# POOL's order at the beginning of a layer: unit 0's power and product before the folds of units 1 and 2

### What does this kernel compute?

```python
def l2norm(t):
    return t / jnp.maximum(jnp.linalg.norm(t, axis=-1, keepdims=True), 1e-12)

def attn_layer(x, Wqkv, qs, ksc, Wo):
    qkv = x @ Wqkv
    q, k, v = jnp.split(qkv, 3, -1)
    ...
    q = l2norm(q) * qs
    k = l2norm(k) * ksc
    ...
    q = q * cos * scale + rotate_half(q) * sin * scale
    k = k * cos * inv + rotate_half(k) * sin * inv
    out = local_attention(q, k, v)
    ...
for i in range(DEPTH):      # DEPTH = 6
    x = attn_layer(shift_tokens(x), ...) + x
    x = ffn_layer(shift_tokens(x), ...) + x
```

### Which lines change?

On POOL, floor, power and product of unit 0 come directly after its fold, and then the folds of units 1 and 2 stand together ahead of floor, power and product of unit 1. On VectorE, the sum of squares of unit 1 stands behind the rotary products and sum of unit 1, no longer between its first and second rotary product.

```diff
@@ POOL, in the loop over layers
                 fold_squares(0, 0)
-                for u in range(2):
-                    fold_squares(u + 1, (u + 1) % 2)
-                    inverse_norms(u, u)
-                    normalise(u, u, first=True)
+                inverse_norms(0, 0)
+                normalise(0, 0, first=True)
+                fold_squares(1, 1)
+                fold_squares(2, 0)
+                inverse_norms(1, 1)
+                normalise(1, 1, first=True)
                 with pool.Fori(1, TILES - 1) as t:
@@ VectorE, in the loop over layers
                 split_x(l, 1, 1)
                 rotated(l, 1, 1, src=RB)
-                sum_squares(l, 1, 1, first=True)
                 direct(l, 1, src=RB)
                 add_products(l, 1, 1, first=True, src=RB)
+                sum_squares(l, 1, 1, first=True)
                 rotated(l, 2, 0)
```

### What did one profiled run look like?

The page is one execution under the profiler, slowest core; times in us unless marked ns, Lnnn a source line. Parts: engine busy times, 40 slices in busy tenths (PEclk is TensorE's granted clock), DMA queues, the critical chain, the costliest instruction groups (busy, mean ns, idle before and its releaser), DMA issues.

```text
span 3613.2 us, 120006 instructions
## 1 busy us (share of the span) xinstructions
PE 3330.2 (92%) x45756; PEld 2744.2 (76%) x45756; DVE 3073.7 (85%) x4962; ACT 1975.1 (55%) x3753; POOL 2762.8 (76%) x1952
## 2 busy tenths in 40 slices
PE   4776899999999999999999999999999998999997
PEld 3565688887788887788887788887788887788886
DVE  4887799996899996899996899996899996899996
ACT  1333565664556654565664556654565654556653
POOL 2333888885888885888884888884888884888883
PEclk8877899999999999999999999999999999999999
DMA  1000000000000000000000000000000001000001
GB/s 41 8 7 28 12 12 10 7 10 28 12 11 10 8 9 28 13 10 11 7 9 28 15 8 10 7 10 29 15 8 10 7 10 35 9 7 10 9 8 51
DMA packets 149009, 52.26 MB, mean 14 GB/s; under 512 B 124860, under 2 KB 147264, under 8 KB 148032
## 3 DMA queue, kind: packets, MB, share of 16 engines
q1 hardware_dynamic: 148928, 51.03, 5.6%
HBM read 23.85 MB, written 2.10 MB: 7 GB/s over the span
## 4 chain that ended last, share of the span: by engine, by line
PE 57%; ACT 15%; DVE 13%; issue 9%; POOL 4%; DVEq 1%; POOLq 0%; SPq 0%; ACTq 0%; DMA 0%
PE banks L649 36%; PE banks L785 10%; PE banks L774 7%; DVE t L1121 6%; ACT prob L560 6%; ACT sq L556 5%; ACT sq L552 2%; PE banks L703 1%; DVE x_l L1028 1%; PE banks L747 1%; POOL frs L466 1%; DVE x_p L1227 1%; DVE x_nm L1015 1%; ACT x_qm L614 1%; PE banks L899 1%
## 5 line engine op out<-in xcount | busy, mean ns | idle before, releaser
L432 POOL TENSOR_TENSOR rinv<-rinv,neghalf 128x16 f32<-128x16 f32 x384 | 1124.0, 2927 | 32.0
L442 POOL TENSOR_TENSOR qk<-t,rinv 128x1024 f32<-128x1024 f32 x384 | 732.0, 1906 | 30.1
L552 ACT ACTIVATE sq<-banks 128x512 f32<-128x512 f32 x385 | 231.3, 601 | 945.0 <-PE banks L649 944.6
L424 POOL TENSOR_TENSOR sq<-sq 128x512 f32<-128x512 f32 x384 | 493.8, 1286 | 286.1 <-ACT sq L556 286.1
L649 PE MATMUL banks<-wqkv_hi,xs_hi 128*128 128x512 f32 (+1 forms) x1538 | 594.6, 387 | 19.1 <-POOL wqkv_lo L409 4.2
L649 PE MATMUL banks<-wqkv_hi,xs_lo 128*128 128x512 f32 (+1 forms) x1538 | 524.6, 341 | 0.0
L649 PE MATMUL banks<-wqkv_lo,xs_hi 128*128 128x512 f32 (+1 forms) x1538 | 523.8, 341 | 0.0
L1106 DVE TENSOR_TENSOR t<-banks,tab 128x1024 f32<-128x1024 f32 x385 | 467.9, 1215 | 20.1 <-ACT sq L556 20.1
L1112 DVE TENSOR_TENSOR banks<-banks,tab 128x1024 f32<-128x1024 f32 x384 | 473.3, 1233 | 12.6
L1121 DVE TENSOR_TENSOR t<-banks,t 128x1024 f32<-128x1024 f32 x384 | 467.9, 1219 | 1.0
L785 PE MATMUL banks<-ident,qk 128*128 128x128 f32 x3072 | 441.9, 282 | 23.2 <-POOL qk L442 23.2
(11 more groups left out here) (122 smaller groups left out, 6264.2 us busy)
## 6 DMA issues: line engine op xcount, KB each, us to landing
wcur<-in_L_ffn_Wqkv_dram SPq DMA_DIRECT2D x7, 1536.0 KB, 6.4
xc<-xf SPq DMA_DIRECT2D x193, 32.0 KB
xc<-xf SPq DMA_DIRECT2D x386, 15.8 KB
wide<-xf SPq DMA_DIRECT2D x48, 128.0 KB
wide<-xf SPq DMA_DIRECT2D x96, 63.0 KB
wcur<-in_L_ffn_Wo_dram SPq DMA_DIRECT2D x7, 512.0 KB, 7.7
xr<-in_x_dram SPq DMA_DIRECT2D x4, 512.0 KB, 6.4
ctxs<-in_ctx_dram SPq DMA_DIRECT2D x32, 64.0 KB, 1.7
```

Source lines behind the costliest of these rows:

```text
L424: pool.tensor_tensor(sq[:, k, :, :, 0:DH // 2], sq[:, k, :, :, 0:DH // 2], sq[:, k, :, :, DH // 2:DH], ALU.add).then_inc(S("a_fold"), 1)
L432: pool.tensor_tensor(rinv[:, k, :, :], rinv[:, k, :, :], neghalf[:, :].rearrange("p (a b) -> p a b", a=2), ALU.pow).then_inc(S("a_rinv"), 1)
L442: pool.tensor_tensor(qk[:, k, :, :, :], t1[:, k, :, :, :], rinv[:, k, :, :].unsqueeze(3).to_broadcast([P, 2, HH, DH]), ALU.mult).then_inc( ...
L552: act.activation(sq[:, k, 0, :, :], src[:, 0, :].rearrange("p (h d) -> p h d", d=DH), ACT.Square).then_inc(S("a_sq_q"), 1)
```

### How fast was the old version?

| what | before |
|---|---|
| time, median of 3 runs (lowest to highest) | 3615.62 us (3615.39 to 3615.98) |
| time of the profiled execution; its span | 3615.1 us; 3613.2 us |
| busy: TensorE, VectorE, POOL, ScalarE | 92%, 85%, 76%, 55% |
| POOL power of the norms, one | 2927 ns |
| POOL product, one; POOL fold, one | 1906 ns; 1286 ns |
| granted TensorE clock, mean | 0.971 |
| chain that ended last: TensorE, ScalarE, VectorE, issue, POOL | 57%, 15%, 13%, 9%, 4% |

### Faster or slower?

Run time stayed within half a per cent, down by 0.32%.

| | before | after |
|---|---|---|
| time, median of 7 runs | 3615.47 us (3613.4 to 3615.98) | 3603.13 us (3602.3 to 3604.98) |
| ratio to before, 95% interval | | 0.9968 [0.9956, 0.998] |
| span of the profiled execution | 3613.2 us | 3600.8 us |
| busy: TensorE, VectorE, POOL, ScalarE | 92%, 85%, 76%, 55% | 92%, 85%, 77%, 55% |
| chain that ended last: TensorE, VectorE, ScalarE, issue, POOL | 57%, 13%, 15%, 9%, 4% | 59%, 14%, 13%, 9%, 3% |

The change took 12.3 us off the median; by the ratio it is 0.32%. The next fence is the timeline of the kernel after at the beginning of its second layer, which starts 0.40 us earlier here than in the trace before (columns: start, us, engine, line, operation, count, idle before and its releaser). The lines of VectorE, ScalarE and TensorE have moved by two.

The account below looks back on a forecast made before the run. The prediction took POOL's wait to set the end of a layer's beginning, with the loop behind moving as a whole; six layers at 2.8 us give 16.8 us off 3615.47, so 3599 us, range 3594 to 3605.

Parts of the forecast that it names:

- The cause: Layer's beginning: POOL idles 5.18 us at unit 1's fold before unit 0's power; unit 0 could be transposed 4.8 us earlier.
- VectorE binds next: Layer's beginning: VectorE's third rotary sum still ends at about 922.7, the first row maximum following at once, not at 925.20.
- only 2.5 of the 4.8 us: Layer's beginning: of the 4.8 us earlier transposes of unit 0, 2.5 us remain, as VectorE's rotary chain does not move.
- strongest way to slower: Folds of units 1 and 2: if unit 0's product slips, VectorE stalls, about 1 us a layer, 3622 us; slower 0.02.
- six layers at 2.8 us: Beginnings of all six layers: each saves 2.8 us, 16.8 us in all.
- 2.3 to 3.0 us earlier: Squares of unit 3, which release the steady loop: they come this much earlier than 927.77 in a layer's beginning.
- end at 916.5, just in time: TensorE's value products at a layer's beginning: their end at 916.5 just allows transposing unit 0 from 916.45.
- up to 0.7 shorter: Projection of unit 3: runs up to 0.7 us shorter if the granted clock no longer falls to 0.50.
- The rival: Clock theory, set out with the experiments: removing TensorE's 4.73 us idle stretch and the low clock behind it pays; no chance given.

### Why was the prediction right in direction and range, and too high in its sum?

A layer's beginning is here the time from POOL's first fold (the first step of a unit's norms, on its squares) to that of unit 3, the fourth unit, behind which the loop runs.

**The cause was named rightly.** The main cause of the measured gain is POOL's order, together with VectorE's move. The floor and power that make unit 0's inverse norms no longer stand behind a fold that waits for ScalarE's squares of unit 1 (4.97 to 6.14 us of waiting in the second to sixth layers, 5.18 in the second): in the second layer the power begins at 911.16 us and not at 916.29, and TensorE's first transposes at 917.62 and not at 921.26. The beginnings of the second to sixth layers shrank from 105.27 to 96.01 us together, which is 9.26 of the 12.4 us between the two traces. The Trainium skill, "TensorE: Matmul & The Clock Gate", section "Architectural detail: the array is 16× 32×32, not 1× 128×128", calls GpSimd, which is POOL here, strict first in, first out for each of its Q7 cores; the trace agrees, as POOL stood still until 914.58 though the sum of squares of unit 0, for which the work behind the fold waits, had been on hand since 911.03.

**VectorE binds next, as forecast.** The forecast let only 2.5 of the 4.8 us by which unit 0 could be transposed earlier through, because VectorE's rotary sum of the third unit, unit 2, would not come earlier. The trace after shows that sum as what releases TensorE's projection of unit 3, after 2.48 us of idleness; the chain that ended last runs through it:

```profile
917.11 0.61 ACT sq L558
...
918.62 0.67 DVE ssq L1133
919.29 1.14 DVE t L1108
920.46 1.25 DVE banks L1114
921.80 1.24 DVE t L1123
923.08 2.93 PE banks L651 x6
```

Over the whole program TensorE's idle time ahead of the transposes fell by 21.3 us and that ahead of the projections rose by 15.3.

**Both halves are needed.** With POOL's order alone the kernel took 1.0007 of the time of before: in the third layer VectorE then waits 1.78 us for the fold of unit 1, and TensorE's wait moves to the projection, 5.03 us. With VectorE's move alone the ratio was 1.0000. The forecast did name this stall of VectorE as its strongest way to slower, should unit 0's product slip. With the sum of squares left at its early place VectorE waited for the fold in all six layers, 1.33 to 2.93 us, and with the whole change it still waited 0.41 us in the first.

**The term that failed: six layers at 2.8 us.** It was mis-sized twice. First, there are five such layers. In the first layer POOL had waited only 1.01 us, not 5.18, the later fold made VectorE wait 0.41 us, and the projection of unit 3, now behind 3.06 us of idleness, ran at a granted clock of 0.50 for 2.93 us and not at 0.99 for 1.67: that beginning became 1.30 us longer. The rows of one layer were carried over to one that begins otherwise. Second, the forecast had the squares of unit 3 come 2.3 to 3.0 us earlier, the upper part of it from a clock that would stay high. The five beginnings gained 1.85 us on average, and that of the second layer 1.31. The granted clock still falls to 0.50, which is 1.2 GHz, in each beginning, twice in every one of the five; in the second layer of the kernel before it fell once. The next fence is windows of the kernel after in its second layer.

```profile
912.40:915.80 3.40, 3.40 (x13) 2.92 (x12) 1.74 (x3) 1.47 (x3) 3.32 (x2) 0.50 0.20 38
915.80:922.60 6.80, 3.99 (x54) 3.14 (x52) 6.59 (x7) 3.21 (x6) 5.83 (x5) 1.00 0.28 68
922.60:926.00 3.40, 2.92 (x7) 1.89 (x8) 2.30 (x4) 1.12 (x2) 2.05 (x2) 0.50 0.00 0
```

The first of them delays the projection and so the squares of unit 1, which start VectorE's rotary chain: it begins at 914.95 where the earlier start of the layer would have given 914.10 (914.50 in the trace before, less 0.40). It delays the value products too, which the forecast had end at 916.5, just in time: the transposes behind them began at 917.62. The second is the projection of unit 3, whose products take 0.63 us each and not 0.40: it ran 2.93 us, where the forecast had it up to 0.7 shorter than the 2.63 of before. In beginnings that ran at the full clock throughout, reached by filling TensorE's idle stretches with transposes that nothing reads, the order was worth 2.41 us, from one beginning of each kernel. That this is near the forecast's 2.5 is in part luck: the squares of unit 3 came only 1.48 us earlier there, and the other 0.93 us is that POOL was free to fold them sooner, which the forecast did not count.

**That the total still lay in the range was luck.** The beginnings of layers account for 9.26 - 1.30 = 7.96 of the 12.4 us between the two traces; by these alone the time would have been about 3607.5 us, an estimate (3615.47 - 7.96), and above the range of 3594 to 3605. The rest lies where no instruction changed: 1.22 us ahead of the first layer, and 3.2 us in the loops. From the fold of unit 3 to the next layer's first fold, the second to fifth layers took from 516.6 to 517.7 us in the traces of all the kernels. With VectorE's move alone, which gained nothing, the six loops together were 2.65 us shorter than in the trace before. So these 3.2 us are not put down to the change; what made them is open.

**The rival.** That the gain came from a higher clock of TensorE does not hold: three of the beginnings of before had a granted clock of 0.84 and took 20.69 to 20.85 us, while the five of after had only 0.82 and took 19.00 to 19.38; where the clock was 1.00 throughout in both kernels, the beginning of the kernel after was 2.41 us shorter. Filling the idle stretch of the kernel before gave a ratio of 0.9998, but held the clock in only one of the five layers, so that run alone does not decide it. The kernel after, filled as well, was 13.5 us faster than that, in part because the clock held better there, 0.87 to 1.00.

### What carries over to other kernels?

On an engine that runs in order, look at each wait at the beginning of a loop and ask what behind it was ready already; then look at who waits for the work that is put later, since one move often needs a second one on another engine. Before multiplying a saving by the number of repetitions, read the first repetition by itself. Here the wait taken from TensorE came back a few instructions later, 2.48 us ahead of the projection, and the low clock with it, so the clock's part of a gain should not be counted until the next wait is known.

### What had not been expected of the hardware

The clock fell at other places in layers that run the same instructions: in the kernel before, a layer's beginning had a mean granted clock of 0.71 to 0.84 and took 20.69 to 21.88 us, while in the kernel after it was 0.82 in all five. In the second layer TensorE was idle 2.01 us after the MLP in the kernel after, and the clock fell soon behind it, at 912.4; 1.93 us of idleness at the same place of the kernel before left it at 1.00 until about 920. The Trainium skill, "TensorE: Matmul & The Clock Gate", section "What's actually happening", calls the number of matmuls that run at the low clock variable from run to run. The runs agree as far as a mean can show it: 26 executions of the kernel before had a mean granted clock of 0.967 to 0.975. In the traces it also varied from layer to layer of one execution.
